# The low part of P of nine leading attention steps: from GpSimd to VectorE, two weight tiles further on

### What does this kernel compute?

```python
q = _rms_norm(q, q_norm_w); k = _rms_norm(k, k_norm_w)      # then heads of 32, rotary on q and k
scores = jnp.einsum('bgnqk,...') * scale                    # 16 heads, causal mask
attn = jax.nn.softmax(scores, axis=-1)
out = einsum('bgnqk,bgkd->bgnqd', attn, v)
x = x + out @ w_out.T
...
gate = _mx_linear(x2d, gate_w)          # _mx_linear(x, w) = _mx_dequant(x) @ _mx_dequant(w).T
up = _mx_linear(x2d, up_w)              # gate_w, up_w: 2048 x 512, down_w: 512 x 2048
h = jax.nn.silu(gate) * up
out = _mx_linear(h, down_w)
```

### Which lines change?

In the leading steps -9 to -1, GpSimd no longer computes the low part of P. VectorE does, and in its program the subtraction stands at the head of the second weight tile after the tile of its step, before the scores of a step that may stand there. It waits for the low part of the step before and for its own high part. GpSimd's program takes it up again at step 0, where it waits for the last one of VectorE. Nothing else differs.

```diff
+TURN = -9
...
+        def low_by_vector(b, c):
+
+            return isinstance(b, int) and TURN <= b + c < 0
...
-                if unit(2):
+                if unit(2) and not low_by_vector(b, c):
                     ge(pool, ph_ready, b + kc - 1)
+                    if not live and b + c == 0:
+                        ge(pool, pl_ready, b + kc - 2)
                     nc.gpsimd.tensor_tensor(pp[:, 1, :], sm[kc % 2].rearrange("p h t -> p (h t)"), pp[:, 0, :],
                                             ALU.subtract).then_inc(pl_ready, 1)
...
+            def low_p(b, c):
+                kc = c + LEAD
+                if low_by_vector(b, c):
+                    ge(v, pl_ready, b + kc - 2)
+                    ge(v, ph_ready, b + kc - 1)
+                    v.tensor_tensor(pp[:, 1, :], sm[kc % 2].rearrange("p h t -> p (h t)"), pp[:, 0, :],
+                                    ALU.subtract).then_inc(pl_ready, 1)
...
             for i in range(SLOTS + 4):
+                early_steps(i - 2, low_p)
                 early_steps(i, scores)
                 setup_item(i)
```

### What did one profiled run look like?

The page is one execution under the profiler, slowest core; times in us unless marked ns, Lnnn a source line. Parts: engine busy times, 40 slices in busy tenths (PEclk is TensorE's granted clock), DMA queues, the critical chain, the costliest instruction groups (busy, mean ns, idle before and its releaser), DMA issues.

```text
span 1356.2 us, 26045 instructions
## 1 busy us (share of the span) xinstructions
PE 1225.8 (90%) x7296; PEld 602.6 (44%) x7296; DVE 1111.4 (82%) x2203; ACT 757.2 (56%) x1585; POOL 1038.9 (77%) x966
## 2 busy tenths in 40 slices
PE   0454549999999999999999999999999999999997
PEld 0233324444444444444444444444444444444442
DVE  7999778888888888888888888888888888876553
ACT  1667774565665666555555555556556556543221
POOL 3878996887888888887888888888888878765552
PEclk9975769999999999999999999999999999999998
DMA  9845744667666566655566566655666666663222
GB/s 315 308 112 131 170 94 90 122 129 139 132 134 129 128 127 128 134 128 129 130 136 129 127 124 134 129 127 129 137 133 133 130 116 133 128 127 79 62 55 55
DMA packets 467286, 177.40 MB, mean 131 GB/s; under 512 B 431904, under 2 KB 436384, under 8 KB 466208
## 3 DMA queue, kind: packets, MB, share of 16 engines
q1 hardware_dynamic: 467232, 176.77, 58.9%
HBM read 55.05 MB, written 16.78 MB: 53 GB/s over the span
## 4 chain that ended last, share of the span: by engine, by line
PE 67%; DVE 11%; POOL 9%; issue 7%; ACT 3%; DMA 2%; POOLq 0%; DVEq 0%; ACTq 0%; SPq 0%
PE bk_acc L646 6%; PE bk_gate L646 6%; PE bk_up L648 6%; PE bk_up L646 6%; PE bk_gate L647 6%; PE bk_up L647 6%; PE bk_gate L648 6%; PE bk_acc L648 6%; PE bk_acc L647 6%; DVE area L1138 2%; PE bk_row L646 2%; PE bk_row L647 2%; PE bk_row L648 2%; PE bk_s L618 2%; POOL area L843 2%
## 5 line engine op out<-in xcount | busy, mean ns | idle before, releaser
L708 ACT ACTIVATE bk_ht<-area 128x512 f32<-128x512 f32 x128 | 77.0, 602 | 291.6 <-POOL area L858 291.6
L848 POOL TENSOR_TENSOR area<-area 128x512 f16<-128x512 f32 x128 | 148.1, 1157 | 100.1 <-ACT area L737 100.1
L843 POOL TENSOR_TENSOR area<-area 128x512 f32<-128x512 f32 x128 | 135.6, 1059 | 110.4 <-DVE area L999 110.3
L646 PE MATMUL bk_acc<-down_t,area 128*128 128x512 f16 x512 | 195.0, 381 | 6.7 <-DMA area<-area 6.7
L646 PE MATMUL bk_gate<-gate_t,area 128*128 128x512 f16 x512 | 194.6, 380 | 1.6 <-DMA area<-area 0.9
L647 PE MATMUL bk_acc<-down_t,area 128*128 128x512 f16 x512 | 194.8, 380 | 0.0
L648 PE MATMUL bk_acc<-down_t,area 128*128 128x512 f16 x512 | 194.8, 380 | 0.0
L647 PE MATMUL bk_gate<-gate_t,area 128*128 128x512 f16 x512 | 194.6, 380 | 0.0
L648 PE MATMUL bk_gate<-gate_t,area 128*128 128x512 f16 x512 | 194.5, 380 | 0.0
L646 PE MATMUL bk_up<-up_t,area 128*128 128x512 f16 x512 | 194.0, 379 | 0.0
L647 PE MATMUL bk_up<-up_t,area 128*128 128x512 f16 x512 | 194.0, 379 | 0.0
(11 more groups left out here) (187 smaller groups left out, 2759.1 us busy)
## 6 DMA issues: line engine op xcount, KB each, us to landing
area<-in_x_dram SPq DMA_DIRECT2D x64, 256.0 KB, 3.0
area<-area SPq DMA_TRANSPOSE x576, 3.1
x_scratch<-area SPq DMA_DIRECT2D x32, 256.0 KB, 2.2
area<-x_scratch SPq DMA_DIRECT2D x32, 256.0 KB, 3.0
out_dram<-area SPq DMA_DIRECT2D x32, 256.0 KB, 2.2
gate_t<-in_L_ffn_gate_w_dram SPq DMA_DIRECT2D x4, 1024.0 KB, 9.5
up_t<-in_L_ffn_up_w_dram SPq DMA_DIRECT2D x1, 4096.0 KB, 19.2
down_t<-in_L_ffn_down_w_dram SPq DMA_DIRECT2D x1, 4096.0 KB, 21.1
```

The lines of the kernel that those rows point to most:

```text
L646: pe.matmul(dst, lhs_hi, rhs_hi, start=start, stop=False)
L843: nc.gpsimd.tensor_tensor(blocks(hd), blocks(yq[(c - 1) % 2]), spread(hm[(c - 1) % 2], NB), ALU.mult).then_inc(hd_ready, 1)
L848: nc.gpsimd.tensor_tensor(hdp[:, 1, :], hd, hdp[:, 0, :], ALU.subtract).then_inc(hlo_ready, 1)
```

### How fast was the old version?

| what | value |
|---|---|
| time, median of three | 1358.58 us |
| profiled execution: its own time / its span | 1357.95 / 1356.2 us |
| TensorE matmul busy | 1225.8 us (90%) |
| VectorE busy | 1111.4 us (82%) |
| ScalarE busy | 757.2 us (56%) |
| GpSimd busy | 1038.9 us (77%) |
| mean granted clock of TensorE | 0.961 |

### What happened to the run time?

Change in run time: +0.35%.

| | before | after |
|---|---|---|
| median of seven runs | 1357.57 us | 1362.01 us |
| range of the runs | 1354.14 to 1358.91 us | 1360.35 to 1362.88 us |
| ratio, 95% interval | | 1.0035 [1.0023, 1.0046] |
| profiled execution: its own time / its span | 1357.95 / 1356.2 us | 1362.88 / 1361.1 us |
| VectorE busy / GpSimd busy | 1111.4 / 1038.9 us | 1120.6 / 1032.3 us |

By the ratio the kernel became 4.8 us slower (0.35% of 1357.6 us; 3.1 to 6.2 us by the interval); the two medians alone differ by 4.4 us.

What follows compares the result with a forecast made beforehand. The prediction took GpSimd's program to pace the tiles at roughly 150 to 200 us, with a ring limiting the gain to 6 us. It took 4 us of that, 1358.6 - 4 = 1354.5 us, range 1349.5 to 1359.5 us.

Steps and rivals of the forecast that it cites:

- The relief of GpSimd: Roughly 150 to 200 us: nine low parts of P leave GpSimd at 1.15 us each, 10.4 us in all.
- What the setup gains or loses passes to the end whole: From about 215 us TensorE is busy without a gap, so the main program keeps its length.
- GpSimd is the fullest engine, so its program sets the pace of those tiles: Roughly 150 to 200 us: GpSimd busy 19.40 of 20 us from 180 us, VectorE 14.78, TensorE 8.79.
- The nine steps fill about 50 us, 6.2 each, and the ring of 5.5 us caps the gain at 6 us: Low part, transposing DMA, next high part and handshakes: eight intervals shrink from 6.2 to 5.5 us, 6 us in all.
- VectorE has room for nine subtractions of about 1 us: Roughly 150 to 200 us: some 9.5 us of subtractions fit into VectorE's 5 us idle in each 20.
- The two forecast lengths of 0.99 and 1.10 us: Times of VectorE's two subtractions of like shape from SBUF, basis for some 9.5 us for the nine moved ones.
- "a little" stretching: Two engines reading SBUF at once may stretch GpSimd's multiplications a little; no separate size given.
- The low part stands 1.7 us later, so I take 4 us of the possible 6: Low part about 1.7 us later on VectorE, transpose and next high part start later; 4 us gain taken.
- The rival that the prediction named: Late low part loses about 1.7 us at eight links, less GpSimd's 10: 1362 us; slower by over 0.2%: 0.14.

### Why was the prediction wrong?

The main cause of the measured 4.8 us has two parts. The low part of P is a link of a ring (ScalarE's high part, the subtraction, the transposing DMA, ScalarE's next high part), and on VectorE this link starts later. And the subtraction has both operands in SBUF, so it collides with GpSimd's instructions and takes 1.04 us in the mean instead of 0.68, in a program that the tiles wait for. The relief of GpSimd, on which the forecast of a gain rested, was worth 2.7 us at most and not enough against it. With the low part one weight tile earlier on VectorE the loss was 1.5 us, with its subtraction cut to 32 of 512 columns 1.4 us, with both 0.0 us.

**"What the setup gains or loses passes to the end whole": right.** The last tile's second rounding was 5.07 us later than before, and the span 4.9 us longer.

**"GpSimd is the fullest engine, so its program sets the pace of those tiles": this is the step that failed.** GpSimd was busy 19.40 of 20 us in one stretch. But with its nine low parts cut from 1.15 to 0.24 us each, and nothing moved, 8.2 us less work made the kernel only 2.7 us faster (interval 1.5 to 3.8), and GpSimd's idle time ahead of its second multiplication grew from 2.6 to 5.8 us, all of it spent waiting for VectorE's rounding. The chain of waits of the kernel before says the same: from 171.7 to 193.2 us it stays on GpSimd, but between 128 and 171.7 us only some 6 us of it are GpSimd's, the rest TensorE's, ScalarE's, VectorE's and the DMA's. One stretch was taken for all of the tiles. The Trainium skill, in "Perfetto Trace Analysis", section "Identifying the Most-Contended Engine", advises to take the engine with the highest occupancy as the most contended one and to optimize it first. By that rule GpSimd was the place in this stretch; this case's runs give a third of the removed time back.

**"The nine steps fill about 50 us, 6.2 each, and the ring of 5.5 us caps the gain at 6 us": misread.** The first and the last of the nine low parts on GpSimd, kernel before:

```profile
129.97 1.16 POOL L852 TENSOR_TENSOR area<-area 128x512 f16<-128x512 f32 x1
...
198.21 1.16 POOL L852 TENSOR_TENSOR area<-area 128x512 f16<-128x512 f32 x1
```

They lie 68.2 us apart, so a step takes 8.5 us in the mean and the change acts from 130 us on, not from 150. The cap of 6 us has no ground in that. (The sum itself, 1358.6 - 4, is 1354.6.)

**"VectorE has room for nine subtractions of about 1 us": the length was right, the conclusion was not.** They took 9.4 us in all, 1.04 each, where 9.5 was forecast, and VectorE had idle time. But they stood right behind the rounding that releases GpSimd's multiplication, and five of the nine ran into it and took 1.22 to 1.56 us; the other four took 0.67 or 0.68 us. The kernel before with nine useless subtractions at these places lost 3.3 us; with nine maxima over as many elements, which take 0.67 us each and have one operand, it lost 1.0 us (interval -0.3 to 2.2). The two forecast lengths of 0.99 and 1.10 us had been read from rows of before, and were themselves stretched: the shortest of the same shapes take 0.68 and 0.69 us. The prediction called it "a little" stretching of GpSimd, and had not seen that VectorE is the one that waits most: 9.4 us against 9 times 0.68, 3.3 us of waiting.

**"The low part stands 1.7 us later, so I take 4 us of the possible 6": the distance was right, its price was not.** From the start of ScalarE's high part to that of the subtraction it was 1.8 us in the mean before and 3.4 us after, 1.6 us more. The subtraction itself was no longer than on GpSimd (1.04 for 1.15 us). The prediction took 2 us off the gain for the lateness and the stretching together. But the idle time of ScalarE ahead of its high part rose from 1.0 to 3.4 us over nine steps, and 3.3 us of that were waits for the transpose. With the low part one tile forward it was 0.5 us, and the kernel had 3.3 us less loss. The rival that the prediction named, 1362 us by a late low part alone, hit the time (1362.01 us), but with luck. It counted 8 times 1.7 us for lateness against 10 us from GpSimd; measured were 3.3 us for lateness and 2.7 us for GpSimd, and a third term was missing, VectorE's work with its collisions, 3.3 us. Together 3.3 + 3.3 - 2.7 = 3.9 us of the measured 4.8.

The terms do not simply add, though. Narrowing the subtraction gave 3.4 us when it was late, but 1.5 us when it was a tile earlier, where the intervals hardly part the two kernels (1.0002 to 1.0021 and 0.9991 to 1.0009). That fits a long link hurting most where the ring waits for it, but it is one reading; the time by step was not isolated.

TensorE's clock is another reading that no run isolates. Between 145 and 150 us the granted clock was 0.80 in the kernel before and 0.53 in the kernel after, and twelve matmuls that the tiles wait for took 4.48 us there instead of 3.58. So 0.9 us of the delay was added by the clock, on top of a delay that the change had made. In the traces of the other kernels the clock of these 5 us was 0.59 with the nine useless subtractions and 0.73 to 0.92 in the rest: the two slowest kernels are the two with the low clock. What of each measured time comes by this way stays open, as each trace is a single execution.

Also open is why the form with 32 columns and one tile earlier, at 0.0 us, lacks the 2.7 us that the narrow low part gave on GpSimd. Its nine small subtractions still took 3.3 us on VectorE, most of it waiting for GpSimd, and VectorE stood 1.0 us for ScalarE; no run took these two away.

### What carries over to other kernels?

Before work is taken off the fullest engine, shrink it in place for one run: that measures the most that the relief can bring, here 2.7 us for 8.2 us of work. Read how far the steps in question reach in the trace before taking one stretch for all of them. Place moved work by what the receiving engine's neighbours do at that moment: an instruction of VectorE with two operands in SBUF, put right behind the one that releases GpSimd, is likely to meet it (here five of nine were stretched). And count a link of a ring by its start and its length together; one tile of delay cost here as much as nine useless subtractions, 3.3 us each.

### What did the runs show of the hardware?

VectorE's subtraction with both operands in SBUF does not slow down beside GpSimd, it waits for the end of GpSimd's instruction: 128x32 took 0.72 us with GpSimd's multiplication ending 0.05 us before it, and 0.13 to 0.19 us with the way free. The wait counts as busy time of the waiting instruction. It goes both ways. Where VectorE's 128x512 subtraction began first, at 158.70 us in the kernel after, GpSimd's small subtraction of 128x128, which takes 0.43 us otherwise, took 0.88 us (GpSimd's timeline):

```profile
158.79 0.88 POOL L889 TENSOR_TENSOR area<-area 128x128 f16<-128x128 f32 x1
```

The roundings of VectorE, with one operand in PSUM and one in SBUF, took 0.68 to 0.69 us beside the same GpSimd instructions, and so did the maxima with their single operand. The Trainium skill says this in "SBUF — State Buffer", section "Who interferes with whom": VectorE and GpSimd share a pair of ports, an instruction of VectorE with two SBUF inputs contends with a GpSimd instruction that reads SBUF, the sharing is an exclusive lock in which the one that issues first is served and the other is blocked, and a reduction on trn2 never contends. The traces here agree on the last three points: 0.72 us for 128x32 behind GpSimd, 0.88 us for GpSimd's 128x128 behind VectorE, and 0.67 to 0.68 us for each of the nine maxima. The ports themselves show in no trace.
